# The next pair's first gather is moved from the start of a slot to behind the transposes of the bases

## The edit

The gather of round 0 of the next pair g is issued at the end of the slot, right behind the transposes of the bases of pair t and ahead of the third phi/g product of image a. On VectorE the mass and the scaled sum of that gather go between the low parts of the second and third phi/g products. The instructions themselves, and all others, are the same.

```diff
 VectorE, slot(t):
-                if em:
-                    mean_mass(t, 0)
-                    mean_v(t, 0)
                 if lp:
                     map_parts(a - 2, 0)
                     map_bias(a - 2, 0)
...
                 if cv:
                     pg_lo(a, 1)
+                if gn:
+                    mean_mass(g, 0)
+                    mean_v(g, 0)
+                if cv:
+                    dve.wait_ge(*vec_x1(b, "x1_3"))
                     pg_lo(a, 2)
-                if cv:
-                    dve.wait_ge(*vec_x1(b, "x1_3"))
                     stats_x1(1, 0, 2)
                     pg_lo(a, 3)
 TensorE, slot(t):
-                if em:
-                    gather(t, 0)
                 if lq and em:
                     result(q, 1, 3, vec_l1(q + 1, "af1"))
...
                 if em:
                     transpose_m(t, lp)
+                if gn:
+                    gather(g, 0)
                 if cv:
                     phi_g(a, 0, 2, None)
                 if cv:
                     phi_g(a, 0, 3, None)
```

More of the change, by code:

```diff
@@ L1200, in slot @@
                     pg_lo(a, 1)
-                    pg_lo(a, 2)
+                if gn:
+                    mean_mass(g, 0)
+                    mean_v(g, 0)
                 if cv:
                     dve.wait_ge(*vec_x1(b, "x1_3"))
+                    pg_lo(a, 2)
                     stats_x1(1, 0, 2)
```

## The computation

```python
x1 = conv1_w @ gn(x) + conv1_b
m = mu
for _ in range(3):
    z = softmax(x1.T @ m, axis=2)
    z_ = z / (EPS + z.sum(axis=1))
    m = l2norm(x1 @ z_)
x = x + bn(conv2_w @ relu(m @ z.T))

f = theta(gn(x)).T @ phi(gn(x)) / N
y = f @ g(gn(x)).T
return x + gn(x) + bn(w_w @ y.T + w_b)
```

## The kernel as it stood

| what | value |
|---|---|
| time, median of 3 runs | 670.4 us (665.56 to 670.51) |
| the profiled execution's own time | 667.26 us |
| its span, mean granted TensorE clock | 665.5 us, 0.943 |
| TensorE matmul (PE) busy | 536.5 us, 81% |
| VectorE (DVE) busy | 511.6 us, 77% |
| ScalarE (ACT) busy | 372.5 us, 56% |
| GpSimd (POOL) busy | 158.2 us, 24% |

### Profiler output for the unedited kernel

One profiled execution on the slowest core, in us unless ns is written; L12 is line 12 of the kernel. 1 busy time (PEld: TensorE's weight loads), 2 busy tenths in 40 slices (PEclk: granted clock), 3 DMA queues, 4 the chain that ended last, 5 costly groups with the idle time before them and its releaser, 6 DMA issues. The chain is left out here.

```text
span 665.5 us, 19373 instructions
## 1 busy us (share of the span) xinstructions
PE 536.5 (81%) x8202; PEld 381.2 (57%) x8202; DVE 511.6 (77%) x1369; ACT 372.5 (56%) x564; POOL 158.2 (24%) x99
## 2 busy tenths in 40 slices
PE   0254557687999799989998998989998999889876
PEld 0153545366576567656765666666765667545543
DVE  5657758868978887888789788978788878867642
ACT  4414726562777467764786378646865423555352
POOL 1500500160205220431134021602052200320220
PEclk9996658698999999999999899999999899999899
DMA  6660190175018800791059303960086004211022
GB/s 263 108 211 1 27 270 24 65 115 204 2 49 169 261 3 3 199 264 48 2 162 233 116 2 116 170 224 2 15 224 146 2 2 160 65 64 64 0 96 96
DMA packets 81270, 70.63 MB, mean 106 GB/s; under 512 B 68640, under 2 KB 68640, under 8 KB 81056
## 3 DMA queue, kind: packets, MB, share of 16 engines
q1 hardware_dynamic: 81184, 69.39, 38.2%
HBM read 35.83 MB, written 16.78 MB: 79 GB/s over the span
## 5 line engine op out<-in xcount | busy, mean ns | idle before, releaser
L410 POOL TENSOR_TENSOR x_l<-x,x_h 128x1024 f16<-128x1024 f32 x32 | 68.9, 2154 | 88.7 <-ACT x_h L537 87.4
L428 POOL TENSOR_TENSOR x_l<-xs,x_h 128x1024 f16<-128x1024 f32 (+1 forms) x32 | 69.0, 2169 | 77.1 <-ACT x_h L524 77.1
L529 ACT ACTIVATE x<-x,gshift,gscale 128x1024 f32<-128x1024 f32 x32 | 39.5, 1235 | 53.7 <-DVE gshift L863 53.7
L997 DVE SCALAR_TENSOR_TENSOR pg_l<-ps,pg_h 128x512 f16<-128x512 f32 x64 | 43.6, 682 | 29.3 <-ACT pg_h L477 29.3
L477 ACT ACTIVATE pg_h<-ps 128x512 f16<-128x512 f32 x64 | 37.6, 596 | 47.0 <-PE ps L1232 47.0
L1226 PE MATMUL ps<-wpg_h,x_h 128*128 128x256 f16 x256 | 60.4, 276 | 0.0
L1226 PE MATMUL ps<-wpg_l,x_h 128*128 128x256 f16 x256 | 60.3, 276 | 0.0
L1226 PE MATMUL ps<-x_h,a_h 128*128 128x512 f16 x128 | 48.9, 382 | 6.0 <-DVE a_h L1020 5.9
L404 POOL TENSOR_TENSOR rstd<-gv,minus_half 128x2 f32<-128x2 f32 x16 | 11.1, 696 | 166.7 <-DVE gv L827 166.7
L1226 PE MATMUL ps<-mp_h,x_h 128*128 128x32 f16 x768 | 42.2, 179 | 10.2 <-ACT x_h L524 8.9
L1226 PEld LDWEIGHTS ps<-mp_h,x_h 128*128 128x128 f16 x768 | 40.6, 97 | 15.3 <-ACT x_h L524 9.0
(11 more groups left out here) (228 smaller groups left out, 1518.3 us busy)
## 6 DMA issues: line engine op xcount, KB each, us to landing
image<-x_dram SPq DMA_DIRECT2D x16, 1024.0 KB, 7.2
xres<-x_dram SPq DMA_DIRECT2D x16, 1024.0 KB, 7.7
out_dram<-pack SPq DMA_DIRECT2D x16, 512.0 KB, 6.5
out_dram<-ob SPq DMA_DIRECT2D x16, 512.0 KB, 6.6
pack<-pack_dram SPq DMA_DIRECT2D x1, 1280.0 KB, 11.7
pack<-pack_dram SPq DMA_DIRECT2D x1, 939.0 KB, 4.7
xt_h<-x_h SPq DMA_TRANSPOSE x32, 4.1
xt_l<-x_l SPq DMA_TRANSPOSE x32, 3.4
```

Of the source, the lines that this page charges most:

```text
L410: nc.gpsimd.tensor_tensor(x1l[:, i, ct, :], x1[:, i, ct, :], x1h[:, i, ct, :], ALU.subtract).then_inc(pool_gn2.sem, 1)
L428: nc.gpsimd.tensor_tensor(xl[:, k, 0:n], xs[:, k, 0:n], xh[:, k, 0:n], ALU.subtract).then_inc(pool_gn1.sem, 1)
L529: nc.scalar.activation(x1[:, i, ct, :], x1[:, i, ct, :], ACT.Identity, bias=gshift2[:, ct:ct + 1], scale=gscale2[:, ct:ct + 1]).then_inc(a ...
L997: nc.vector.scalar_tensor_tensor(pl[:, 2 * j:2 * j + 2, :].rearrange("p t c -> p (t c)"), ps[:, 4 + j % 2, :], S_PHI / (S_XN * S_W), ph[:, ...
```

## Measured

The edit cost 2.7% of the run time.

| what | before | after |
|---|---|---|
| median time, measured together | 669.28 us | 686.76 us (684.02 to 688.15, 4 runs) |
| ratio, after to before | | 1.0266 (95% interval 1.0211 to 1.032) |
| the profiled execution: its time, its span | 667.26 us, 665.5 us | 688.15 us, 686.2 us |
| PE busy | 536.5 us | 549.0 us |
| DVE busy | 511.6 us | 513.2 us |

What follows compares the result with a forecast made beforehand. TensorE, 81% busy, was taken as the engine that work queues for in the steady slots. Losing 0.7 to 1 us at each of five boundaries and half at the first made about 4 us: 674 us, range 665 to 681 us.

Steps and rivals of the forecast that it cites:

- The gather hides the wait for the summed map: Slot boundary: TensorE's 3.2 us gather covers the wait for VectorE's map; moved, TensorE idles about 1 us there.
- The gather costs about 2.9 us in its new place: Before the third phi/g product: gather takes some 2.9 us at full speed, moving the rest of the slot about 2.8 us.
- mass and scaled sum cost nothing there: VectorE, end of slot: both fit where it waits 1.23 us for ScalarE, so they add no time.
- The result product starts 0.7 us late: Boundary on TensorE: last result product starts near 379.9 instead of 379.19 us, after the later summed map.
- VectorE's relief: Boundary: VectorE loses a 0.68 us wait and about 2 us of work, without gain, as squares await W1.
- The counter-case: After the boundary VectorE sets the pace: 12 us back, about 658 us; faster by over 1% had chance 0.15.
- 0.7 to 1 us is lost at each of five boundaries: Slot boundaries: 0.7 to 1 us lost at each of five, half at the first, about 4 us in all.

## Review

### Why the prediction was wrong

The forecast was 674 us, some 4 us slower, and the measured time is 686.76 us, 17.5 us slower. The direction of the forecast time and the place of the loss were right; the size was not, and a slowdown of over 1% had been given a chance of 0.33 only.

**Main cause.** In its old place the gather kept TensorE busy while VectorE summed the next image's map, for which the following result product has to wait. With the gather gone from there, TensorE stands idle for 1.68 us at each of five boundaries between slots, and this costs twice. The granted clock, which in the kernel before fell to half for about 3.4 us at three of the five, now falls at all five and stays at half for about 7 us. In this time TensorE runs two result products, a rebuild and the W1 product, the matmuls of the results at 0.61 to 0.63 instead of 0.38 us. With unused matmuls in TensorE's three waits around the boundary, and nothing else altered, the changed kernel went from 1.0266 to 1.0116 of the kernel before: 10.0 us of its time were the low clock. And at full clock too a boundary is longer by 1.8 us: the gather puts 2.82 us ahead of the map, and only 1.05 us come back behind it, because TensorE waits where the gather was.

**The sum of the loss.** Ten us are the move itself at full clock (the changed kernel against the kernel before, both with added matmuls: 1.0116 and 0.9966). The low clock adds 10.0 us, and 2.3 us go off because the kernel before also lost that much to it: 10.0 + 10.0 - 2.3 = 17.7 us. The change in the low clock is thus 7.7 us of it. By their intervals, the first two are good to some 4 or 5 us, and as all three come from the ratios of which the loss is one, they add up to it in any case. The traces show the place by themselves: the five boundaries took 19.5 us more and the first one 1.1 us more, of 20.7 us between the two profiled spans.

Step by step:

- *The gather hides the wait for the summed map.* Right, but the wait was larger: TensorE waits 1.68 us there, where about 1 us was forecast. Nor is the map an operand of that product, as the forecast had it: the product's own map is an older image's. It waits because its result goes to the PSUM bank from which VectorE is still summing the map (bank 6, in the kernel's text).
- *The gather costs about 2.9 us in its new place and moves the rest of the slot by 2.8 us; mass and scaled sum cost nothing there.* Right: the summed map comes 18.97 instead of 16.15 us after the first logits, 2.82 us later, and the low part of the third phi/g product still waits for ScalarE.
- *The result product starts 0.7 us late.* Right for the one boundary that the forecast read: counted from the first logits it starts at 19.90 instead of 19.13 us, 0.77 us late. But the low clock had made it late there in the kernel before; at a boundary at full clock it started at 18.15 us, and 19.90 us is 1.75 us late.
- *VectorE's relief does not help, because the squares of u wait for the W1 product behind the result.* Right: VectorE stood idle for 3.07 us ahead of `u`, which the squares follow. The counter-case, that VectorE sets the pace and 12 us come back, did not happen.
- *0.7 to 1 us is lost at each of five boundaries and half of it at the first, about 4 us.* This step failed, and the longer low clock is the larger reason. The estimate let the result product and what follows run at the speed they had before; in the changed kernel they ran at half clock. The boundary that was read went from 30.73 to 34.04 us and so lost 3.3 us where 0.7 to 1 us was forecast: 1.8 us for the move at full clock, and 1.5 us because the low clock cost 2.5 us there instead of 1.0 us. The first boundary lost 1.1 us where half a microsecond at most was forecast.
- The same step had too small a term at full clock as well, because the one boundary that was read was itself one with the low clock. Two of the five boundaries before ran at full clock throughout and took 29.73 us; with the holes filled the changed kernel took 31.51 us. The move costs 1.8 us, not 0.7 to 1. Of the 2.82 us put ahead of the summed map, only 1.05 us came back behind it (4.77 to 3.72 us).

The Trainium skill, in "TensorE: Matmul & The Clock Gate", section "Loop structure matters more than you think", says that the loop nest determines whether matmuls stay warm. The traces agree: the same matmuls, issued in another order, ran at 0.61 to 0.63 instead of 0.38 us.

The kind of work behind the fall does not explain why the clock came back later. With six unused matmuls of 512 columns put into the hole alone, it still fell at two boundaries and was back after about 3.4 us, while TensorE ran matmuls of 512 columns; with the rebuilds and the W1 product put there instead it fell at one, and was back as early. In the changed kernel the fall came inside the hole and the clock stayed low for about 7 us. So the later return goes with the hole. Why the clock falls at some boundaries and not at others with the same work is open.

### What to carry to other kernels

Work that looks movable may be what keeps TensorE busy while another engine finishes what the next product waits for. Before moving it, look at what is left in its place: the wait that it hid, and the granted clock in that stretch, at several repetitions and not at one. Where a hole must stay, price the products behind it at half clock, or put ready work into it: with the rebuilds and the W1 product moved there, the kernel took 676.12 us in place of 686.76 us. And look at what the wait is for. Here it is a bank of PSUM and not an operand, so the result might go to another bank with no wait; no run tried this.

### What the runs showed of the hardware that was not expected

The granted clock fell with no long idle time ahead. In the kernel before it went to half at about 374.7 us, after three us in which TensorE was busy for 2.07 us, with single waits of about 0.7 us. The same instruction stream at the boundary 70 us earlier (from 303 to 313 us) kept 1.00 throughout, so one execution has both kinds of boundary. The clock fell to the 1.2 GHz level and to nothing between: the Trainium skill, in "TensorE: Matmul & The Clock Gate", section "What's actually happening", gives the array two speeds, 1.2 and 2.4 GHz, and every stretch here reads 0.50 or 1.00 unless the clock changed within it.

Work that nothing uses can pay: seven added matmuls at each of five boundaries made the unchanged kernel 0.34% faster (0.06 to 0.62%).
